# An opening in another order, half the matmuls for the row of maxima, and a second norm from a covariance

## The chip, the cores and the metric

The kernel runs on all 8 cores of one Trainium2 chip, one program with other data on each. A core has five engines with queues of their own: TensorE (PE in the profile; its weight loads are PEld) for matmuls, VectorE (DVE), ScalarE (ACT) and GpSimd (POOL) for the rest, and SyncE (SP), which here only issues transfers. Engines wait for each other by semaphores; each takes its instructions in the order of its queue. The metric is the time of one execution on the slowest core, in microseconds (us).

## The reference

A transformer block over 4 sequences of 1024 tokens, 128 channels wide, in float32. Attention has 16 heads of 64, is causal and scaled by 1/8; the FFN has 384 hidden units and integer weights that stand for multiples of 1/127:

```python
def norm(x):
    m, v = x.mean(-1, keepdims=True), x.var(-1, keepdims=True)
    return (x - m) / sqrt(v + 1e-5)

x1 = x + norm(attention(norm(x)))        # q, k, v, causal softmax, then @ wo.T
out = x1 + norm(ffn(norm(x1)))           # (silu(gate) * up) @ w_down.T
```

## The kernel before

**Shares.** Two cores share one sequence: each takes 512 of its 1024 queries (`ROWS`, every second one, as 4 blocks of 128) and all keys. There is no exchange between cores.

**Precision.** Each operand of a product is held as two float16 parts, a high one and a low remainder, and each product is three matmuls: high by high, low by high, high by low (L552 to L554 for projections). So most steps are a pair: ScalarE copies a result out of PSUM as the high part, then VectorE takes the remainder as the low part (L990).

**What a head needs.** The softmax takes a maximum of each query's row first. "s" multiplies the high parts of queries and keys, one bank of 512 scores at a time (L649, L651), in five banks a head, two buffers in turn; VectorE reduces each to a column of maxima (L1013) and combines them in `neg_max` (L1021, L1026). "m" turns these columns into a row: four matmuls of a column, broadcast over 128, with an identity (L589) put 4x128 values into one bank, and one ScalarE copy of 1x512 (L865) takes them as an extra row of the stacked queries, by which the next product subtracts the maximum. "st" then makes the transposed scores in five slots (L672 to L675, `st_ps`, two buffers); ScalarE takes the exponential twice, as float32 `p_f` (L882) and as float16 `p_hi` (L885); the difference `p_lo` is taken on GpSimd (L1196) or, for the slots in `DVE_LO`, on VectorE (L1035). "pv" multiplies with V (L704 to L708), and VectorE divides (L1043, L1047). Pairs of heads are turned ("o") and multiplied with the output weights into `y_ps` (L753 to L756). In the last head the products with V go slot by slot ("slot", L727).

**Order.** One list, `ITEMS`, sets the order on TensorE, ScalarE and GpSimd, and `ITEMS_DVE` that on VectorE. Both are an opening written by hand (`START`, `START_DVE`), a loop in which scores run some slots ahead, and an end written by hand (`LAST_SCORES` and what follows). `FIRST_BANKS` gives the PSUM banks of the first small tasks.

**Opening.** SyncE's queue loads x, the identity, masks and weights; ScalarE's queue issues the loads of the first columns of wk, wq and wv. x is normed, turned (L546) with warming matmuls on zeros between (L578, and `WARM_KEYS` two more, L602), and split into `xT_hi` and `xT_lo`. The first pair of heads has its projections stacked twice ("kd", "qd", in halves of the keys), then come head 2's and 3's ("k", "q") and the first values ("v"). Head 1's low halves pass through a staging tile and GpSimd (L1204). GpSimd also scales and splits the weights, three steps for each set (L1185, L1187, L1189).

**Tail.** y is normed and added to the own rows: statistics (L945), aggregate (L952), padding (L955), the power -1/2 on GpSimd (L1156), centring (L1079), scaled sum x1 (L1087). Then x1 is normed the same way to `x1n` (ScalarE L906, VectorE L1097), turned, split (L911, L1102), and goes through gate and up (L793, L794), silu and down (L803, L809) to z. z is normed and added to x1 (L1079, L1087) and stored. Meanwhile `KEEP_WARM` matmuls on zeros (L815) run on TensorE. The lines that the tail's variance hangs on are

```python
def x1_stats(m):
    dve.wait_ge(x1_done, m + 1)
    stats(4 + m, [x1[:, 2 * m + c, :] for c in range(2)])
```

## Time and profile before

| | us |
|---|---|
| median of 3 runs | 163.01 (162.31 to 163.27) |
| the profiled execution | 162.53 |
| its span, slowest core (core 0) | 160.7 |
| spans of the 8 cores | 159.1 to 160.7 |

| engine, core 0 | busy us | share | instructions |
|---|---|---|---|
| PE | 145.4 | 90% | 2009 |
| DVE | 132.2 | 82% | 337 |
| ACT | 125.1 | 78% | 263 |
| POOL | 108.4 | 67% | 160 |

The profile is of one execution: the span is from the first to the last instruction on a core, and what lies between it and the execution's own time is outside the program's instructions. Busy shares are averages over stages with different limits, so stretches of the trace are read apart.

### The profile page before, as it was taken

To read this page: it belongs to the slowest core of one execution; us is meant where nothing else is said; L and a number is where in the kernel's file an instruction comes from. 1 tells how busy PE (TensorE), PEld (TensorE's weight loads), DVE (VectorE), ACT (ScalarE), POOL (GpSimd) and SP (SyncE) were. 2 spreads that over 40 slices of the span, in tenths; PEclk is the share of its full clock that TensorE was granted. 3 is DMA by queue.
4 is the path that set the end of the run, shared out by engine and by line. 5 is a ranking of instruction groups with operands and counts; after the bars stand their busy time and mean duration, and the time that the engine had idled before them with its cause. 6 is when DMAs were issued, how large, how long until landed. Compare 5 with 4: busy or idle time off the path is not lost.

```text
span 160.7 us, 5321 instructions; the slowest of 8 cores (159.1 to 160.7 us)
## 1 busy us (share of the span) xinstructions
PE 145.4 (90%) x2009; PEld 107.6 (67%) x2009; DVE 132.2 (82%) x337; ACT 125.1 (78%) x263; POOL 108.4 (67%) x160
## 2 busy tenths in 40 slices
...
GB/s 132 224 188 278 147 158 184 194 117 159 179 139 158 187 119 0 213 150 4 52 214 102 4 119 218 26 4 166 197 4 6 0 4 4 0 4 0 0 0 65
DMA packets 12425, 16.56 MB, mean 103 GB/s; under 512 B 1712, under 2 KB 7984, under 8 KB 12400
## 3 DMA queue, kind: packets, MB, share of 16 engines
...
q8 instruction: 16, 0.26, 0.8%
q10 hardware_dynamic: 432, 0.20, 0.4%
...
HBM read 5.60 MB, written 0.26 MB: 36 GB/s over the span
## 4 chain that ended last, share of the span: by engine, by line
PE 58%; DVE 15%; ACT 10%; issue 7%; POOL 5%; DMA 3%; SPq 0%; DVEq 0%; ACTq 0%; POOLq 0%
PE st_ps L672 8%; PE st_ps L674 6%; PE o_ps L708 5%; PE o_ps L704 5%; PE o_ps L705 5%; PE s_ps L649 4%; PE misc_ps L552 4%; PE misc_ps L553 3%; PE misc_ps L554 3%; DMA x_sb<-xk 3%; ACT p_hi L885 3%; PE s_ps L651 3%; DVE part_max L1013 3%; PE misc_ps L546 2%; DVE bst L945 2%
## 5 line engine op out<-in xcount | busy, mean ns | idle before, releaser
L1196 POOL TENSOR_TENSOR p_lo<-p_f,p_hi 128x448 f16<-128x448 f32 (+1 forms) x67 | 71.2, 1075 | 19.5 <-ACT p_hi L885 19.3
L1013 DVE TENSOR_REDUCE part_max<-s_ps 128x1 f32<-128x512 f32 (+1 forms) x80 | 53.6, 683 | 5.4 <-PE s_ps L651 5.0
L882 ACT ACTIVATE p_f<-st_ps 128x448 f32<-128x448 f32 (+1 forms) x80 | 46.3, 579 | 6.9 <-PE st_ps L675 6.1
L885 ACT ACTIVATE p_hi<-st_ps 128x448 f16<-128x448 f32 (+1 forms) x80 | 46.6, 582 | 0.0
L672 PE MATMUL st_ps<-qs_all,ks_all 128*128 128x512 f16 (+7 forms) x128 | 33.4, 289 | 1.9 <-ACT p_hi L885 1.2
L705 PE MATMUL o_ps<-v_ext,p_hi 128*128 128x64 f16 x300 | 32.9, 193 | 0.0
L704 PE MATMUL o_ps<-v_ext,p_hi 128*128 128x65 f16 x300 | 32.8, 192 | 0.0
L708 PE MATMUL o_ps<-v_ext,p_lo 128*128 128x65 f16 x300 | 29.8, 194 | 0.0
L674 PE MATMUL st_ps<-qs_all,ks_all 65*128 65x448 f16 (+6 forms) x112 | 29.5, 277 | 0.0
L704 PEld LDWEIGHTS o_ps<-v_ext,p_hi 128*128 128x128 f16 x300 | 27.9, 98 | 1.6
L705 PEld LDWEIGHTS o_ps<-v_ext,p_hi 128*128 128x128 f16 x300 | 26.1, 97 | 2.4
L708 PEld LDWEIGHTS o_ps<-v_ext,p_lo 128*128 128x128 f16 x300 | 24.0, 97 | 0.0
L675 PE MATMUL st_ps<-qs_all,ks_all 128*128 128x64 f16 x128 | 23.7, 194 | 0.0
L649 PE MATMUL s_ps<-ks_all,qs_all 128*128 128x512 f16 (+1 forms) x64 | 20.4, 327 | 1.0 <-DVE part_max L1013 1.0
L675 PEld LDWEIGHTS st_ps<-qs_all,ks_all 128*128 128x128 f16 x128 | 12.7, 100 | 5.4 <-issue 0.2
L1156 POOL TENSOR_TENSOR rstd<-veps,minus_half 128x2 f32<-128x2 f32 (+1 forms) x8 | 6.4, 794 | 14.7 <-DVE veps L955 14.7
L651 PE MATMUL s_ps<-ks_all,qs_all 128*128 128x128 f16 x128 | 15.1, 220 | 0.2 <-DVE part_max L1013 0.2
L672 PEld LDWEIGHTS st_ps<-qs_all,ks_all 128*128 128x128 f16 x128 | 12.1, 99 | 4.5 <-ACT p_hi L885 2.5
L990 DVE SCALAR_TENSOR_TENSOR v_ext<-misc_ps,v_ext 128x512 f16<-128x512 f32 x15 | 10.2, 686 | 4.2 <-ACT v_ext L870 4.2
L651 PEld LDWEIGHTS s_ps<-ks_all,qs_all 128*128 128x128 f16 x128 | 10.1, 97 | 2.4 <-DVE part_max L1013 0.4
L674 PEld LDWEIGHTS st_ps<-qs_all,ks_all 65*128 65x128 f16 x112 | 11.0, 98 | 0.8
L1035 DVE TENSOR_TENSOR p_lo<-p_f,p_hi 128x448 f16<-128x448 f32 (+1 forms) x13 | 10.0, 771 | 1.7 <-ACT p_hi L885 1.7
...
## 6 DMA issues: line engine op xcount, KB each, us to landing
...
```

Source lines behind the costliest of these rows:

```text
L649: last = mm(o[:, 0:full * P], q[:, 0, rows], k[:, 0, t0 * P:(t0 + full) * P], start=True, stop=True)
L651: last = mm(o[:, (t - t0) * P:(t - t0 + 1) * P], q[:, 1 + t % 2, rows], k[:, 1, t * P:(t + 1) * P], start=True, stop=True)
L672: mm(o, k[:, 0, key], q[:, 0, q0:ROWS], start=True, stop=False)
L674: mm(o[:, GROUP:], k[0:HEAD + 1, 1, key], q[0:HEAD + 1, 3, q1:ROWS], start=False, stop=False)
L675: last = mm(o[:, 0:GROUP], k[:, 1, key], q[:, 3, q0:q1], start=False, stop=True)
L704: mm(o, chunk(p_hi, t), value(t)[:, HEAD:2 * HEAD + 1], start=start, stop=False)
L705: mm(o[:, 0:HEAD], chunk(p_hi, t), value(t)[:, 0:HEAD], start=False, stop=False)
L708: return mm(o, chunk(p_lo, t), value(t)[:, HEAD:2 * HEAD + 1], start=False, stop=stop)
L882: nc.scalar.activation(p_f[:, j, 0:SLOT_WIDTH[j]], scored, ACT.Exp)
L885: nc.scalar.activation(slot_part(p_hi, h, j), scored, ACT.Exp).then_inc(exp_done, 1)
L1013: nc.vector.tensor_reduce(part_max[:, h % 2, cols], s_ps[:, n % 2, 0:len(parts) * keys].rearrange("p (i k) -> p i k", k=keys), AX_X, ALU.m ...
L1196: gp.tensor_tensor(slot_part(p_lo, h, j), p_f[:, j, 0:SLOT_WIDTH[j]], slot_part(p_hi, h, j), ALU.subtract).then_inc(lo_done["pool"], 1)
```

## The change

**Opening.** The first two banks of head 0's scores come after four of the six stacked projections instead of after all, and the other banks are laid between the keys of head 1 and the projections of heads 2 and 3. Where a key or query projection needs the low half of x, that matmul is now last, and only it waits for it (`product3_low_last`). The scores wait for the halves they use and no more. The two warming matmuls before the keys are gone and one of the 22 at the start. The first wq and wv loads move from ScalarE's queue to SyncE's, and ScalarE's and GpSimd's first weight steps are in another order.

On TensorE, from the first keys' successors to the first banks of scores (L552 to L554 before and L587 to L590 after are projections, L649 and L690 scores). Before:

```order
L552 MATMUL y_ps<-xT_hi,w_twice_hi 128x512
L553 MATMUL y_ps<-xT_lo,w_twice_hi 128x512
L554 MATMUL y_ps<-xT_hi,w_twice_lo 128x512
L552 MATMUL misc_ps<-xT_hi,w_twice_hi 128x512
L553 MATMUL misc_ps<-xT_lo,w_twice_hi 128x512
L554 MATMUL misc_ps<-xT_hi,w_twice_lo 128x512
L552 MATMUL misc_ps<-xT_hi,w_twice_hi 128x512
L553 MATMUL misc_ps<-xT_lo,w_twice_hi 128x512
L554 MATMUL misc_ps<-xT_hi,w_twice_lo 128x512
L649 MATMUL s_ps<-ks_all,qs_all 128x512 x2
L552 MATMUL st_ps<-xT_hi,w_hi 128x512
```

After:

```order
L587 MATMUL y_ps<-xT_hi,w_twice_hi 128x512
L588 MATMUL y_ps<-xT_hi,w_twice_lo 128x512
L590 MATMUL y_ps<-xT_lo,w_twice_hi 128x512
L690 MATMUL s_ps<-ks_all,qs_all 128x512 x2
L587 MATMUL misc_ps<-xT_hi,w_twice_hi 128x512
L588 MATMUL misc_ps<-xT_hi,w_twice_lo 128x512
L590 MATMUL misc_ps<-xT_lo,w_twice_hi 128x512
L587 MATMUL misc_ps<-xT_hi,w_twice_hi 128x512
L588 MATMUL misc_ps<-xT_hi,w_twice_lo 128x512
L590 MATMUL misc_ps<-xT_lo,w_twice_hi 128x512
L690 MATMUL s_ps<-ks_all,qs_all 128x256
L692 MATMUL s_ps<-ks_all,qs_all 128x128 x6
```

The first scores stand two projections earlier, and the next banks follow two projections later.

**Row of maxima.** `neg_max` holds zeros but for two columns, 64 apart, in each of two blocks of 128, so that one matmul turns two columns at once: its result has one maximum row in partition 0 and one in partition 64. Two matmuls take the place of four, and two copies of 256 values that of one of 512: ScalarE takes the middle half from partition 64, VectorE the outer quarters from partition 0. Both are waited for by the first transposed scores of the head and by the bank's next user.

On VectorE, from the key copy to the low halves behind head 0's maxima. Before:

```order
L987 SCALAR_TENSOR_TENSOR qs_all<-o_ps,qs_all 64x512
L996 COPY qs_all<-qs_all 64x1024
L1013 TENSOR_REDUCE part_max<-s_ps 128x1 x3
L1013 TENSOR_REDUCE part_max<-s_ps 128x2
L1021 TENSOR_SCALAR neg_max<-part_max 128x1
L1013 TENSOR_REDUCE part_max<-s_ps 128x1
L1021 TENSOR_SCALAR neg_max<-part_max 128x1
L1026 TENSOR_SCALAR neg_max<-part_max 128x1 x2
L990 SCALAR_TENSOR_TENSOR k_lo<-st_ps,k_hi 128x512 x2
```

After:

```order
L1084 TENSOR_REDUCE part_max<-s_ps 128x1
L1067 COPY qs_all<-qs_all 64x1024
L1084 TENSOR_REDUCE part_max<-s_ps 128x1 x2
L1084 TENSOR_REDUCE part_max<-s_ps 128x2
L1094 TENSOR_SCALAR neg_max<-part_max 128x1
L1084 TENSOR_REDUCE part_max<-s_ps 128x1
L1094 TENSOR_SCALAR neg_max<-part_max 128x1
L1099 TENSOR_SCALAR neg_max<-part_max 128x1 x2
L1058 SCALAR_TENSOR_TENSOR qs_all<-o_ps,qs_all 64x512
L1044 CAST qs_all<-st_ps 1x2x128
L1084 TENSOR_REDUCE part_max<-s_ps 128x1
```

The first maximum stands ahead of the query copy, the query's low half (L1058) behind the maxima, and behind that the new copy (L1044).

**Splits.** The six slots 2 of heads 0, 2, ... 10 leave `DVE_LO`, so GpSimd takes them.

**End of attention.** In `LAST_SCORES` the products of head 14 stand earlier, and the first slot of head 15 ahead of its last scores. `KEEP_WARM` goes from (23, 4, 1) to (20, 4, 1).

**Tail.** The own rows' statistics are taken on VectorE in heads 12 and 13, and GpSimd centres them (`xoc`) there. The variance of x1 is then put together: own variance, plus twice the covariance of own rows and y times y's rstd, plus y's part; the covariance is one product with an accumulated output for each block (L1164). x1n comes from `u_sum` (y times rstd plus `xoc`), a shift and a bias; the whole x1 is formed later (L1206). GpSimd takes one power for four values where it took two. z is centred on ScalarE (with the sign turned), and the last sum has its second operand reversed (L1215).

On VectorE, from the statistics of y on. Before:

```order
L945 BN_STATS bst<-y_ps 128x6 x2
L952 BN_AGGR mv<-bst 128x2 x2
L955 TENSOR_SCALAR veps<-mv 128x2
L945 BN_STATS bst<-y_ps 128x6 x2
L1079 TENSOR_SCALAR yn<-y_ps,mv 128x128 x2
L952 BN_AGGR mv<-bst 128x2 x2
L955 TENSOR_SCALAR veps<-mv 128x2
L1087 SCALAR_TENSOR_TENSOR x<-yn,rstd,xo_sb 128x128 x2
L1079 TENSOR_SCALAR yn<-y_ps,mv 128x128 x2
L945 BN_STATS bst<-x 128x6 x2
L1087 SCALAR_TENSOR_TENSOR x<-yn,rstd,xo_sb 128x128 x2
L952 BN_AGGR mv<-bst 128x2 x2
```

After:

```order
L996 BN_STATS bst<-y_ps 128x6 x2
L1164 SCALAR_TENSOR_TENSOR yn,twice_cov<-y_ps,xoc 128x128
L1003 BN_AGGR mv<-bst 128x2 x2
L1009 TENSOR_SCALAR veps<-mv 128x2
L1164 SCALAR_TENSOR_TENSOR yn,twice_cov<-y_ps,xoc 128x128
L996 BN_STATS bst<-y_ps 128x6 x2
L1164 SCALAR_TENSOR_TENSOR yn,twice_cov<-y_ps,xoc 128x128
L1003 BN_AGGR mv<-bst 128x2 x2
L1173 TENSOR_SCALAR half_var<-mv,rstd,twice_cov 128x1 x2
L1009 TENSOR_SCALAR veps<-mv 128x2
L1181 TENSOR_SCALAR veps<-half_var,rstd,own_var 128x1 x2
L1164 SCALAR_TENSOR_TENSOR yn,twice_cov<-y_ps,xoc 128x128
```

Centring and sums (L1079, L1087) and the statistics of x1 are gone from the front; covariances (L1164) and steps on single columns (L1173, L1181) stand there.

```diff
-DVE_LO = {(h, 2) for h in range(0, 11, 2)} | {(HEADS - 2, j) for j in (2, 3)} | {(HEADS - 1, j) for j in range(NS)}
+DVE_LO = {(HEADS - 2, j) for j in (2, 3)} | {(HEADS - 1, j) for j in range(NS)}
...
-WARM_UP = 22
+WARM_UP = 21
...
-WARM_KEYS = 2
-KEEP_WARM = (23, 4, 1)
+KEEP_WARM = (20, 4, 1)
...
-    misc_items(("x", 0, 0), ("x", 1, 0), ("kd", 0, 0), ("kd", 0, 1), ("qd", 0, 0), ("kd", 1, 0), ("kd", 1, 1))
-    + misc_items(("qd", 1, 0)) + [("s", 0, 0), ("s", 0, 1)] + misc_items(("k", 1, 0)) + [("s", 0, 2)]
...
+    misc_items(("x", 0, 0), ("x", 1, 0), ("kd", 0, 0), ("kd", 0, 1), ("qd", 0, 0), ("kd", 1, 0)) + [("s", 0, 0), ("s", 0, 1)]
+    + misc_items(("kd", 1, 1), ("qd", 1, 0)) + [("s", 0, 2), ("s", 0, 3)] + misc_items(("k", 1, 0)) + [("s", 0, 4)]
...
 LAST_SCORES = (
-    [("st", LAST, 0), ("st", LAST, 1), ("pv", LAST - 1, 0), ("st", LAST, 2), ("st", LAST, 3), ("pv", LAST - 1, 1)]
-    + [("st", LAST, 4), ("pv", LAST - 1, 2), ("pv", LAST - 1, 3), ("end", LAST, 0)]
+    [("st", LAST, 0), ("st", LAST, 1), ("pv", LAST - 1, 0), ("pv", LAST - 1, 1), ("st", LAST, 2), ("pv", LAST - 1, 2)]
+    + [("st", LAST, 3), ("slot", LAST, 0), ("st", LAST, 4), ("pv", LAST - 1, 3), ("end", LAST, 0)]
 )
...
+OWN = {("st", HEADS - 4, i): ("stats", i) for i in range(BLOCKS)} | {("st", HEADS - 3, 0): ("moments", 0)}
+OWN_CENTRE = ("st", HEADS - 3, 2)
...
             sp.dma_start(ident[:, :], ident_in).then_inc(const_in, 16)
+            for w in FIRST_WEIGHTS[1:]:
+                sp.dma_start(w_raw[:, w, 0, :], (wq, wk, wv)[w][:, 0:P]).then_inc(w_first_in[w], 16)
...
+            def product3_low_last(o, stationary, moving, wait_low):
+
+                (sh, sl), (mh, ml) = stationary, moving
+                mm(o, sh, mh, start=True, stop=False)
+                mm(o, sl, mh, start=False, stop=False)
+                wait_low()
+                return mm(o, sh, ml, start=False, stop=True)
...
-                    for c, i in enumerate(MAX_ORDER):
-                        last = mm(bank[:, i * P:(i + 1) * P], neg_max[:, u % 2, c:c + 1].to_broadcast([P, P]),
-                                  ident16[:, :], start=True, stop=True)
+                    for c in (0, 2):
+                        last = mm(bank[:, (2 - c) // 2 * P:(4 - c) // 2 * P],
+                                  neg_max[:, u % 2, c // 2, :], ident16[:, :], start=True, stop=True)
...
                     pe.wait_ge(misc_hi, misc_at("m", h, 0) + 1)
+                    pe.wait_ge(m_by_dve, h + 1)
...
-                    nc.scalar.copy(qs[(u // 2) % K_BUFS][u % 2][HEAD:HEAD + 1, 3, :],
-                                   misc_bank(n)[HEAD:HEAD + 1, :]).then_inc(misc_hi, 1)
+                    wait_m_dst(act, u)
+                    nc.scalar.copy(m_dst(u, slice(P, 3 * P)), misc_bank(n)[HEAD:HEAD + 1, 0:2 * P]
+                                   ).then_inc(misc_hi, 1)
...
+            def outer_maxima(h):
+
+                n = misc_at("m", h, 0)
+                dve.wait_ge(misc_filled, n + 1)
+                wait_m_dst(dve, h)
+                to = m_dst(h, slice(0, 4 * P)).rearrange("p (b c) -> p b c", c=P)
+                nc.vector.tensor_copy(to[:, 0::3, :], misc_bank(n)[0:1, 0:2 * P].rearrange("p (b c) -> p b c", c=P)
+                                      ).then_inc(m_by_dve, 1)
...
+            def covariance(i):
+
+                stt(out=yn[:, i, :], in0=y_tok(i // 2)[i % 2], scalar=2.0 / DIM, in1=xoc[:, i, :], op0=ALU.mult,
+                    op1=ALU.mult, accum_out=twice_cov[:, i:i + 1]).then_inc(cov_done, 1)
+
+            def partial_variance(m):
+
+                dve.wait_ge(rstd_done[2 + m], 1)
+                dve.wait_ge(cov_done, 2 * m + 2)
                 for c in range(2):
...
+                    i, r = 2 * m + c, rstd[:, 2 + m, c:c + 1]
+                    last = ts(half_var[:, i:i + 1], mv[:, 2 + m, c, 1:2], r, twice_cov[:, i:i + 1], ALU.mult, ALU.add)
+                last.then_inc(half_var_done, 1)
...
+            def centre_own():
+
+                pool.wait_ge(own_moments_done, 1)
+                gp.tensor_tensor(xoc[:, :, :], xo_sb[:, 0:BLOCKS, :],
+                                 own_mv[:, :, 0].unsqueeze(2).to_broadcast([P, BLOCKS, DIM]), ALU.subtract
+                                 ).then_inc(own_centred, 1)
...
+            make_rstd(2, 2)
+            pool.wait_ge(veps_done[3], 1)
+            pool.wait_ge(veps_done[4], 1)
+            gp.tensor_tensor(rstd[:, 3:5, 0:2], veps[:, 3:5, 0:2], minus_half[:, :].rearrange("p (a b) -> p a b", b=2),
+                             ALU.pow).then_inc(rstd_done[3], 1)
```

## Rows read from the trace of the kernel before

**Rows 1.** The spans of cores 0 and 1, with their mean granted clock.

```profile
core 0: 160.7 us, clock 0.982
core 1: 160.4 us, clock 0.984
```

**Rows 2.** Windows of the opening, cores 0 and 1: length, busy (count) per engine, PEclk, DMA.

```profile
core 0: us, PE busy (x) PEld busy (x) DVE busy (x) ACT busy (x) POOL busy (x), PEclk, DMA share, GB/s
...
21.50:25.00 3.50, 3.07 (x18) 2.03 (x17) 1.56 (x4) 2.45 (x5) 2.71 (x6) 0.54 0.76 173
...
21.50:25.00 3.50, 2.79 (x28) 2.12 (x29) 2.77 (x6) 2.57 (x6) 3.35 (x8) 1.00 0.67 155
```

**Rows 3.** TensorE's timeline, core 1: start, us, engine, line, operation, count, [idle before].

```profile
11.16 0.59 PE L602 MATMUL s_ps<-zeros 128*128 128x512 f16 x2
...
12.74 0.39 PE L552 MATMUL st_ps<-xT_hi,w_twice_hi 128*128 128x512 f16 x1 [0.34 <-DVE xT_lo L990]
...
16.14 0.60 PE L649 MATMUL s_ps<-ks_all,qs_all 128*128 128x512 f16 x2
...
21.80 0.38 PE L672 MATMUL st_ps<-qs_all,ks_all 128*128 128x512 f16 x1 [0.33 <-DVE k_lo L990]
...
27.37 0.38 PE L589 MATMUL y_ps<-ident,neg_max 128*128 128x128 f16 x4 [0.20 <-DVE neg_max L1026]
...
29.48 0.38 PE L672 MATMUL st_ps<-qs_all,ks_all 128*128 128x512 f16 x1 [0.78 <-ACT qs_all L865]
```

**Rows 4.** VectorE's timeline, core 1.

```profile
11.99 0.69 DVE L990 SCALAR_TENSOR_TENSOR xT_lo<-misc_ps,xT_hi 128x512 f16<-128x512 f32 x1 [0.52 <-ACT xT_hi L870]
...
16.01 0.54 DVE L996 COPY qs_all<-qs_all 64x1024 f16<-64x1024 f16 x1
16.57 1.89 DVE L1013 TENSOR_REDUCE part_max<-s_ps 128x1 f32<-128x512 f32 x3
...
24.27 1.31 DVE L1013 TENSOR_REDUCE part_max<-s_ps 128x1 f32<-128x512 f32 x2 [0.73 <-PE s_ps L651]
```

**Rows 5.** A window of the body, core 0: PE, PEld, DVE, ACT, POOL, PEclk.

```profile
31.00:136.40 105.40, 102.79 (x1686) 82.97 (x1685) 92.29 (x207) 98.08 (x207) 81.67 (x109) 1.00 0.44 100
```

**Rows 6.** The waits of the body, core 0: us in total, times, longest.

```profile
POOL p_lo L1196 <- ACT p_hi L885: 17.7, 27, 2.6
```

**Rows 7.** Single lines, core 0: ns min/median/max, first and last start us.

```profile
L589 PE MATMUL misc_ps<-ident,neg_max x56: 217/218/219, 36.7 to 128.8; 128*128 128x128 f16 x56
...
L865 ACT CAST qs_all<-misc_ps x14: 577/577/577, 37.7 to 130.1; 1x512 f16<-1x512 f32 x14
...
L1035 DVE TENSOR_TENSOR p_lo<-p_f,p_hi x13: 612/627/1228, 30.9 to 137.2; 128x448 f16<-128x448 f32 x12, 128x512 f16<-128x512 f32 x1
...
L1196 POOL TENSOR_TENSOR p_lo<-p_f,p_hi x67: 1032/1037/1523, 23.2 to 131.7; 128x448 f16<-128x448 f32 x52, 128x512 f16<-128x512 f32 x15
```

**Rows 8.** Groups by line and shape, core 0: busy us, mean ns.

```profile
L1189 POOL TENSOR_TENSOR w_lo<-w_raw,w_hi 128x128 f16<-128x128 f32 x21 | 9.0, 431 | 1.8
...
L1156 POOL TENSOR_TENSOR rstd<-veps,minus_half 128x4 f32<-128x4 f32 x2 | 2.1, 1030 | 0.5 <-DVE veps L955 0.5
...
L1047 DVE TENSOR_TENSOR o_n<-o_ps,recip 128x256 f32<-128x256 f32 x15 | 6.4, 425 | 0.9
```

**Rows 9.** TensorE's waits from 130 to 142 us, core 0.

```profile
PE st_ps L672 <- ACT p_hi L885: 0.8, 2, 0.5
```

**Rows 10.** The timeline of the tail, core 0.

```profile
141.60 0.49 DVE L945 BATCH_NORM_STATS2 bst<-y_ps 128x6 f32<-128x128 f32 x2 [0.77 <-PE y_ps L756]
...
146.28 0.70 POOL L1156 TENSOR_TENSOR rstd<-veps,minus_half 128x2 f32<-128x2 f32 x1 [1.57 <-DVE veps L955]
...
147.07 0.40 ACT L906 ACTIVATE x1n<-x1c,rstd 128x128 f32<-128x128 f32 x1 [5.18 <-POOL rstd L1156]
...
149.20 0.28 PE L793 MATMUL s_ps<-x1T_hi,fT 128*128 128x256 f16 x1
...
156.94 0.60 DVE L1079 TENSOR_SCALAR zn<-misc_ps,mv 128x128 f32<-128x128 f32 x2
...
157.46 1.13 DVE L1087 SCALAR_TENSOR_TENSOR out_sb<-zn,rstd,x 128x128 f32<-128x128 f32 x4
```

More of the change, by code:

```diff
@@ new lines, in sums @@
+            def sums(m):
+                for c in range(2):
+                    i, r = 2 * m + c, rstd[:, 2 + m, c:c + 1]
+                    last = ts(shift[:, i:i + 1], mv[:, 2 + m, c, 0:1], r, None, ALU.mult)
+                last.then_inc(shift_done, 1)
+                for c in range(2):
+                    i, r = 2 * m + c, rstd[:, 2 + m, c:c + 1]
+                    last = stt(out=u_sum[:, i, :], in0=y_tok(m)[c], scalar=r, in1=xoc[:, i, :], op0=ALU.mult, op1=ALU.add)
+                last.then_inc(u_done, 1)
```

233 lines of the change are left out of this document (147 added, 86 removed).

## The prediction

> **What bounds the kernel now.** I read the spans first [rows 1]: 160.7 us on core 0, 160.4 on core 1. The profiled execution took 162.53, so 1.8 us lie outside the slowest span, and the median of the runs, 163.01, is 0.5 above it. The windows of the opening [rows 2] show that cores 0 and 1 are late for different reasons: core 0 has TensorE at a granted clock of 0.54, near the lower of its two levels (1.2 GHz), from 21.5 to 25 us; core 1 is at 1.00 there. I take core 1 as the base: it has no drop of the clock in it, and it is 0.3 us from the slowest.
>
> Then the program is read in four stretches, by what comes last in each. **Opening**, to head 1's first transposed scores at 29.48: a relay between engines. TensorE's rows [rows 3] show two warming matmuls at 11.16, the second projection waiting until 12.74 for the low half of x, the first scores at 16.14 after five projections, and head 1's transposed scores waiting at 29.48 for ScalarE's copy of the row of maxima. VectorE's rows [rows 4] show the first maximum at 16.57, and later a maximum that waits for its scores. **Body**, 31 to 136.4: TensorE is busy for 102.79 of 105.40 us [rows 5], at the full clock, ScalarE for 98.08, VectorE for 92.29, GpSimd for 81.67. The bound is TensorE's stream, with 2.6 us of waits in it. **Last scores**: TensorE waits 0.8 us for p_hi [rows 9]. **Tail**, from 141.60: nearly one chain through VectorE and GpSimd [rows 10].
>
> **Opening.** Two 128x512 warming matmuls go: they take 0.59 together, so the projections behind them start 0.43 sooner [rows 3]. (The one of 22 that goes at the start lies ahead of x and costs nothing.) The second projection needs x's low half, ready at 11.99+0.69=12.68 [rows 4], but now only for its last matmul, and ends near 13.0. A projection takes 0.65 to 0.68 (five in 12.74 to 16.14), so the query projection is filled at 13.65; its high copy on ScalarE takes about 0.6, and the first scores start near 14.4 instead of 16.14. On VectorE the two low halves of the keys (0.69 each) and the key copy (about 0.5, as the query's) come first: the first maximum starts near 14.9 instead of 16.57. From there VectorE does five maxima (three take 1.89 [rows 4]), the query copy of 0.54 that used to lie ahead, and four small steps, some 0.5: TensorE's row of maxima at about 19.1. The query's low half (0.69) and VectorE's half of the new copy follow, so head 0's transposed scores start near 20.3 instead of 21.80 [rows 3].
>
> Two ways lead from there to head 1's transposed scores. By ScalarE: it needed 7.68 (21.80 to 29.48) for head 0's ten exponentials, the copies of v and the row; with the row's copy shorter by 0.2, 20.3+7.5=27.8. By VectorE: from the first maximum to the row of head 1 it was 27.37-16.57=10.80; now 1.6 more lies in it (query copy, its low half, row copy), less a part of waits like the 0.73 at 24.27 [rows 4]: 14.9+12.4-0.5=26.8 for the row, and 28.0 with the 1.2 that the copy and the scores need behind it. Both give 27.8 to 28.4. Taken: **-1.4**; bounds -0.8 (the waits stay, and others come) and -2.0 (they vanish).
>
> Loads: two first weights leave ScalarE's queue for SyncE's, behind x and the identity and ahead of the second weights. Nothing of x is queued behind them, and the second weights come a few transfers later, for projections of head 1 that now also come later. Taken at 0; if the first query weights came late, the query projection would, and the gain shrinks by as much.
>
> **Row of maxima.** Four 128x128 matmuls become two. Four take 0.38 and one 0.218 [rows 3, 7], a pitch of 0.054; two fewer in each of 14 heads are 1.5 us of TensorE's stream. ScalarE's copy of 0.58 [rows 7] becomes half as wide, off the path, though ScalarE releases p_hi. VectorE gains a copy of 2x128 values in one partition. The trace has no such copy. From below its cost is nothing, from above 0.69, a pass over a 128x512 bank [rows 4]; I take 0.4, by the 128x256 pass of 0.425 [rows 8]. It stands in VectorE's queue ahead of the next maximum, and a late maximum holds TensorE's next bank of scores. VectorE gets 14 x 0.4 = 5.6 and about 1.8 for the statistics of the own rows (two take 0.49 [rows 10]), and loses six splits of at least 0.63, 3.8: 3.6 more on 92.29, which fits in 105. So TensorE keeps most of the 1.5, less new waits: **-0.9**, bounds 0 and -1.5.
>
> **Splits.** Six of VectorE's splits (0.63 in the median, up to 1.23) go to GpSimd, at 1.04 each [rows 7]. GpSimd is busy for 81.67 of 105.40 [rows 5] and waits 17.7 us for p_hi [rows 6]; 6.2 more fit. A pair of heads lasts 14.9 us (105.40 over the 14.2 heads in it, twice); GpSimd then owes ten splits and up to three sets of weights, each of three steps none longer than 0.43 [rows 8], about 1.1: 10 x 1.075 + 3.4 = 14.1. It fits by 0.8 us a pair, so the cost is taken as 0. The Trainium skill, "GPSIMD Engine Reference", 4.1 "Engine selection", speaks against this edit: two-input elementwise work belongs on VectorE, with GpSimd about twice as slow. The rows agree on the size (1.04 against 0.63); with all six differences on the path the sum would be 2.5 us worse, about 161.1.
>
> **Last scores.** Products with V move ahead of scores that waited for p_hi, and the last head's first slot ahead of its last scores. **-0.6** of the 0.8 [rows 9], bounds 0 and -0.8.
>
> **Tail.** Until now x1's variance was taken from x1; now it is the own rows' variance plus a covariance plus y's variance, so the power needs no x1. Between 141.60 and the power at 146.28 [rows 10] VectorE loses two pairs of centrings and two pairs of sums (0.52 a pair, as 156.94 to 157.46), a pair of statistics and one of aggregates (0.7): 2.8. It gains three products with accumulation (0.26 each by the same pitch) and four tiny steps, 0.5 with their waits on each other: 1.3. The power starts near 144.8, takes 1.03 for four values where two took 0.70 [rows 8, 10], and one more small step (the bias) follows on VectorE: x1n starts near 146.1 instead of 147.07. ScalarE's second x1n stands ahead of its first x1T copy and waits for the second sums: 0.4 lost again. Gate-up: -0.5. An accumulating product is not in the trace: from below it costs no more than a plain pass, from above a 128x512 pass of 0.69, 0.4 more on each of three, 1.2. I take the plain pass, since it reads the same bank and writes the same tile. The Trainium skill, "ScalarE: Activation LUTs", "What ACT_TABLE_LOAD costs", gives about 0.09 us for each per-partition operand of an activation; x1n's has one more than the 0.40 one in [rows 10], and by that 0.1 to 0.2 of this gain goes.
>
> At the end four centrings of z leave VectorE for ScalarE, which is idle there: the first pair stood ahead of the second statistics (0.52), the second, at 156.94, ahead of the first results at 157.46 [rows 10]. The second power then runs from about 156.6 to 157.3, and the last two results end near 157.95 instead of 157.46+1.13=158.59: -0.6. The four whole x1 on VectorE lie beside gate-up. GpSimd's centring of the own rows (128x512, some 1.1 like a split) is in head 13, where it has no weights left: 0; without that cover it would be 1.1. Tail **-1.1**, bounds +0.1 (-1.1 and the 1.2 of accumulation) and -1.7.
>
> **Sum.** -1.4-0.9-0.6-1.1 = -4.0 on core 1: 156.4; with 1.8 outside 158.2; with most of the median's 0.5, **158.6**. Core 0 gains the same, so it stays the slower by its 0.3 unless its drop goes too; that lies within the rounding.
>
> **Rivals.**
> 1. *VectorE comes late.* The copies cost 0.69, or fall ahead of maxima that TensorE waits for: the body's 0.9 is lost and 0.3 of the opening: 159.8. For: VectorE would be over 90% busy in the body. Against: TensorE's waits there are 2.6 us in all, so few of them can be VectorE's now.
> 2. *The clock drops further.* Warming matmuls go and the opening is another. If the slowest core has one more stretch like core 0's in [rows 2], where it got through 18 matmuls while core 1 got through 28, it loses ten at 0.10 (2.79/28), 1.0 us: 159.6. Against: the new order keeps TensorE supplied sooner.
> 3. *The tail doesn't shorten*: 0.4 more for each accumulation: 159.8.
> 4. *GpSimd becomes the bound*, and the kernel slower. Place: heads 1 to 12, six pairs, where the weights are made. A pair binds when a split's mean passes (14.9-3.4)/10 = 1.15 us, against 1.075 now; each 0.01 more costs 0.1 a pair, 0.6 in all. At 1.24 the time is 158.6+5.4=164.0. For: single splits took 1.52 [rows 7]. Against: the median is 1.037, and the wait of 17.7 us. The rule on engine selection above stands on this side.
> 5. *More than the sum*: 2.0 in the opening, 1.4 in the body: 157.5.
>
> **How the numbers follow.** Forecast 0.55 (157.8 to 159.4), rival 1 0.15, rival 2 0.10, rival 3 0.06, rival 4 0.05, rival 5 0.09. The range, 157.2 to 160.6, holds all but rival 4, the far end of 5 and mixtures of the first three. About 0.5%, 0.8 us, is what a measurement of this kernel can tell from no change; only rival 4 and a pile of the others end above 162.2. Faster 0.93, same 0.03, slower 0.04.
>
> **What would show it.** On core 1: head 0's first maximum near 14.9, head 1's transposed scores near 28.0. In the body TensorE as busy as now with 28 matmuls fewer, GpSimd's wait for p_hi down to about 12 us and not to 0. In the tail 7.1 us from the first statistics of y to gate-up instead of 7.6, and results that follow the second power of z at once. The forecast is wrong if TensorE's waits in the body pass 4 us, if a core shows a second stretch at half the clock, or if the power of four starts later than 3.6 us after those statistics.

## The result and the profile after

The changed kernel takes 161.93 us in the median of 20 runs (160.42 to 164.18), the kernel before, beside it, 162.95; the ratio is 0.9922 [0.9895, 0.9948]. It is faster by 0.8%, but by 1.0 us where 4.4 were forecast (163.01 to 158.6), and 161.93 lies 1.3 above the end of the range, 160.6. The profiled execution took 161.99, with a span of 160.2. In some of the later executions half of the cores show a granted clock of 0.81 to 0.89 in windows between 44 and 52 us, and stages are then read from the other half.

The spans come first. These are four of the eight cores after, with their mean granted clock; before, all lay between 159.1 and 160.7 [rows 1]:

```profile
core 1: 156.6 us, clock 0.989
core 2: 160.2 us, clock 0.980
...
core 5: 156.8 us, clock 0.993
core 6: 160.1 us, clock 0.983
```

Cores 2 and 6 are 3.5 us later than 1 and 5, so in this execution the change hit some cores and not others; in the next execution core 6, late here, ends at 155.7. The table cuts the program at the starts of TensorE's first 128x512 transposed scores of heads 1, 2, 4 and 15, the end of the last y, gate-up, and VectorE's end (us):

| stage | before, core 1 | after, core 1 | after, core 2 |
|---|---|---|---|
| first transpose of x to head 1 | 20.48 | 18.60 | 18.60 |
| head 1 to 2 | 8.99 | 8.79 | 8.79 |
| head 2 to 4 | 13.79 | 14.03 | **17.23** |
| head 4 to 15 | 78.55 | 78.72 | 78.74 |
| head 15 to the end of y | 10.36 | 9.45 | 9.45 |
| y to gate-up | 7.64 | 7.78 | 7.78 |
| gate-up to the last result | 9.39 | 8.81 | 8.80 |

One stage carries the whole difference between the cores: before, heads 2 to 4 took 13.8 on every core, after, 14.0 to 17.4. TensorE's timeline there, core 2, and three windows of it (the columns are those of [rows 2]):

```profile
41.60 0.58 PE L690 MATMUL s_ps<-ks_all,qs_all 128*128 128x512 f16 x1 [2.24 <-DMA qs_all<-q_hi]
41.98 0.26 PE L750 MATMUL o_ps<-v_ext,p_hi 128*128 128x65 f16 x1
```

```profile
36.00:40.00 4.00, 3.31 (x37) 2.64 (x37) 3.45 (x11) 3.44 (x9) 3.65 (x6) 1.00 1.08 250
40.00:44.00 4.00, 2.40 (x21) 1.65 (x22) 1.57 (x3) 1.16 (x3) 1.51 (x2) 0.66 1.08 223
44.00:48.00 4.00, 4.00 (x67) 3.17 (x65) 2.78 (x6) 2.92 (x7) 2.07 (x2) 0.91 0.17 51
```

The scores of head 4 wait 2.24 us for a transfer, the stacking of head 4's queries (`qs_all<-q_hi`). In the window of the wait the granted clock is 0.66, between its two levels (1.2 and 2.4 GHz), and a 128x65 matmul takes 0.26 where it takes 0.19 on core 1. In the two windows up to 44 us the DMA engines are fully busy (1.08). The stage is 3.4 us longer than before; 2.24 of that is the wait, and the other 1.2 falls where the clock is 0.66 and 0.91.

By core, from 0 to 7, the wait is 1.9, 0.5, 2.2, 1.6, 1.5, 1.1, 2.2 and 2.0 us. The clock falls on cores 2 and 6 alone, the two slowest. Cores 0 and 7 wait nearly as long and stay at 1.00, and their stage (15.54 and 15.64) is longer than before by no more than the wait. The window of the wait on core 0:

```profile
40.00:44.00 4.00, 2.47 (x49) 2.15 (x50) 2.87 (x7) 2.31 (x6) 2.00 (x3) 1.00 0.98 227
```

SyncE's queue shows what the stacking stands behind (issue time, core 2); before:

```profile
28.77 0.59 SPq L492 DMA_DIRECT2D w_raw<-wo  x1
33.63 0.62 SPq L508 DMA_DIRECT2D ks_all<-k_hi  x1
...
36.06 0.62 SPq L518 DMA_DIRECT2D qs_all<-q_hi  x1
```

After:

```profile
30.37 0.59 SPq L520 DMA_DIRECT2D w_raw<-wo  x1
31.83 0.62 SPq L536 DMA_DIRECT2D ks_all<-k_hi  x1
...
34.35 0.82 SPq L546 DMA_DIRECT2D qs_all<-q_hi  x1
```

`w_raw<-wo` is the load of the output weights, 512 KB, issued behind the stackings of heads 2 and 3; `ks_all<-k_hi` is the first stacking of heads 4 and 5, and the `qs_all<-q_hi` shown is the last of head 4's to land. Before, the first follows 4.86 us behind the load, and the load lands in 6.0 us; now it follows 1.46 us behind, and the load takes 8.6. The `qs_all<-q_hi`, of 64 KB, landed 3.4 us after its issue and now lands after 7.1. The load isn't alone: right ahead of it, in every variant, stand 640 KB for the third set of stacked buffers (`qs_all<-aux_q`, `ks_all<-aux_k`). Counted from the core's first transpose (8.19 before, 8.66 after), the load is issued 1.1 us later (20.58, 21.71), behind stackings that come later in the new opening, and the stackings behind it 2.3 earlier (25.44, 23.17), since head 1's scores and with them the next projections come earlier. By core the first stacking now follows the load by 2.0, 2.4, 1.5, 2.2, 2.3, 2.4, 2.1 and 1.9 us (before, by 4.6 to 6.3): cores 1 and 5, with the longest distance, wait least, and core 2, with the shortest, waits 2.2. No line of the load is in the diff.

The other stages answer to the forecast's steps. The opening on core 1 [rows 3, 4]:

```profile
13.28 0.60 PE L690 MATMUL s_ps<-ks_all,qs_all 128*128 128x512 f16 x2
...
13.79 0.69 DVE L1084 TENSOR_REDUCE part_max<-s_ps 128x1 f32<-128x512 f32 x1
...
19.29 0.38 PE L718 MATMUL st_ps<-qs_all,ks_all 128*128 128x512 f16 x1
...
25.63 0.27 PE L626 MATMUL misc_ps<-ident,neg_max 128*128 128x128 f16 x2 [0.85 <-DVE neg_max L1099]
...
26.83 0.38 PE L718 MATMUL st_ps<-qs_all,ks_all 128*128 128x512 f16 x1
```

The first scores start at 13.28, the first maximum at 13.79, the transposed scores of heads 0 and 1 at 19.29 and 26.83. The row of maxima of head 1 still waits 0.85 for VectorE. Core 0's stretch with a clock of 0.54 [rows 2] is gone; its window of 21.5 to 25 us is now as follows, and no other core falls below 1.00 there:

```profile
21.50:25.00 3.50, 3.50 (x42) 2.99 (x41) 2.81 (x6) 3.24 (x8) 2.71 (x5) 1.00 0.36 83
```

GpSimd's wait for `p_hi` on core 0 falls from 17.7 [rows 6] to:

```profile
POOL p_lo L1321 <- ACT p_hi L926: 13.0, 21, 1.6
```

The tail, core 1 [rows 10]:

```profile
137.86 0.50 DVE L996 BATCH_NORM_STATS2 bst<-y_ps 128x6 f32<-128x128 f32 x2 [0.77 <-PE y_ps L802]
...
138.27 0.27 DVE L1164 SCALAR_TENSOR_TENSOR yn<-y_ps,xoc 128x128 f32<-128x128 f32 x1
138.47 0.08 DVE L1164 DVE_READ_ACCUMULATOR yn<-y_ps,xoc 128x1 f32 x1
...
140.85 1.01 POOL L1375 TENSOR_TENSOR rstd<-veps,minus_half 128x4 f32<-128x4 f32 x1 [1.17 <-DVE veps L1181]
...
141.90 0.45 DVE L1173 TENSOR_SCALAR half_var<-mv,rstd,twice_cov 128x1 f32<-128x1 f32 x2 [0.22 <-POOL rstd L1375]
142.39 0.45 DVE L1181 TENSOR_SCALAR veps<-half_var,rstd,own_var 128x1 f32<-128x1 f32 x2
142.76 0.20 DVE L1199 TENSOR_SCALAR bias<-shift,rstd 128x1 f32<-128x1 f32 x1
...
143.00 0.49 ACT L948 ACTIVATE x1n<-u_sum,bias,rstd 128x128 f32<-128x128 f32 x1 [4.86 <-DVE bias L1199]
...
144.34 0.49 ACT L948 ACTIVATE x1n<-u_sum,bias,rstd 128x128 f32<-128x128 f32 x1 [0.84 <-DVE bias L1199]
...
145.60 0.28 PE L839 MATMUL s_ps<-x1T_hi,fT 128*128 128x256 f16 x1
...
152.95 0.64 DVE L1215 SCALAR_TENSOR_TENSOR out_sb<-zn,rstd,x 128x128 f32<-128x128 f32 x2
153.79 0.61 DVE L1215 SCALAR_TENSOR_TENSOR out_sb<-zn,rstd,x 128x128 f32<-128x128 f32 x2 [0.20 <-POOL rstd L1281]
```

From the statistics of y (137.86) the power of four values starts after 2.99 us, x1n after 5.14 (before 5.47, 141.60 to 147.07) and gate-up after 7.74. The results (152.95) stand right behind VectorE's last padding, and the last pair 0.2 behind the second power.

### The profile page after: what moved, and what is told of

Same layout as the page of the kernel before. It is cut to its first block, busy times and chain, and to the rows that moved or that the text cites. A ratio compares the mean times of both kernels' runs of the same rounds, so it can differ in the third digit from the quotient of the medians.

```text
span 160.2 us, 5332 instructions; the slowest of 8 cores (156.6 to 160.2 us)
## 1 busy us (share of the span) xinstructions
PE 144.6 (90%) x1971; PEld 106.4 (66%) x1971; DVE 135.0 (84%) x362; ACT 123.2 (77%) x267; POOL 115.0 (72%) x167
## 4 chain that ended last, share of the span: by engine, by line
PE 62%; DVE 16%; ACT 8%; issue 5%; DMA 4%; POOL 1%; POOLq 0%; SPq 0%; DVEq 0%; ACTq 0%
PE st_ps L718 8%; PE st_ps L720 6%; PE s_ps L690 5%; PE s_ps L809 5%; PE o_ps L754 4%; DMA qs_all<-q_hi 4%; PE o_ps L750 4%; PE o_ps L751 4%; DVE part_max L1084 4%; PE s_ps L692 3%; PE misc_ps L587 3%; ACT p_hi L926 2%; PE misc_ps L590 2%; PE misc_ps L588 2%; DVE v_ext L1061 2%
## 5 line engine op out<-in xcount | busy, mean ns | idle before, releaser
L1321 POOL TENSOR_TENSOR p_lo<-p_f,p_hi 128x448 f16<-128x448 f32 (+1 forms) x73 | 77.1, 1074 | 15.1 <-ACT p_hi L926 14.9
L750 PE MATMUL o_ps<-v_ext,p_hi 128*128 128x65 f16 x300 | 33.5, 194 | 0.0
L751 PE MATMUL o_ps<-v_ext,p_hi 128*128 128x64 f16 x300 | 33.5, 194 | 0.0
L754 PE MATMUL o_ps<-v_ext,p_lo 128*128 128x65 f16 x300 | 30.3, 195 | 0.0
L750 PEld LDWEIGHTS o_ps<-v_ext,p_hi 128*128 128x128 f16 x300 | 28.2, 99 | 1.7
L751 PEld LDWEIGHTS o_ps<-v_ext,p_hi 128*128 128x128 f16 x300 | 26.5, 98 | 2.4
L690 PE MATMUL s_ps<-ks_all,qs_all 128*128 128x512 f16 (+1 forms) x64 | 20.9, 332 | 3.0 <-DMA qs_all<-q_hi 2.2
L692 PE MATMUL s_ps<-ks_all,qs_all 128*128 128x128 f16 x128 | 14.9, 218 | 0.2 <-DVE part_max L1084 0.2
L1281 POOL TENSOR_TENSOR rstd<-veps,minus_half 128x2 f32<-128x2 f32 (+1 forms) x6 | 5.0, 834 | 11.7 <-DVE veps L1009 10.6
L1061 DVE SCALAR_TENSOR_TENSOR k_lo<-misc_ps,k_hi 128x512 f16<-128x512 f32 x13 | 8.9, 688 | 3.4 <-ACT k_hi L911 3.4
L1061 DVE SCALAR_TENSOR_TENSOR v_ext<-misc_ps,v_ext 128x512 f16<-128x512 f32 x13 | 8.9, 685 | 2.6 <-ACT v_ext L911 2.6
```

What stands on the lines that cost most here:

```text
L690: last = mm(o[:, 0:full * P], q[:, 0, rows], k[:, 0, t0 * P:(t0 + full) * P], start=True, stop=True)
L692: last = mm(o[:, (t - t0) * P:(t - t0 + 1) * P], q[:, 1 + t % 2, rows], k[:, 1, t * P:(t + 1) * P], start=True, stop=True)
L750: mm(o, chunk(p_hi, t), value(t)[:, HEAD:2 * HEAD + 1], start=start, stop=False)
L751: mm(o[:, 0:HEAD], chunk(p_hi, t), value(t)[:, 0:HEAD], start=False, stop=False)
L754: return mm(o, chunk(p_lo, t), value(t)[:, HEAD:2 * HEAD + 1], start=False, stop=stop)
L1321: gp.tensor_tensor(slot_part(p_lo, h, j), p_f[:, j, 0:SLOT_WIDTH[j]], slot_part(p_hi, h, j), ALU.subtract).then_inc(lo_done["pool"], 1)
```

## The experiments

### Is it the load?

My theory: the load of the output weights ahead of head 4's stackings costs the gain, and moved behind them (it isn't needed before head 4) the kernel comes near the forecast. Rivals: the stackings are late for their own reasons (the new order), or the slow cores are slow by the clock alone. Five kernels test this. **wo_late** issues the load with the next group, behind the stackings of heads 4 and 5, and its first use moves from head 2 to head 4:

```diff
-OUTPUT_WEIGHTS = {("st", 2, 2): 0, ...
+OUTPUT_WEIGHTS = {("st", 4, 0): 0, ...
...
                 if u == 1:
                     spare(2)
-                    sp.dma_start(w_raw[:, 3, :, :]..., wo).then_inc(w_in[3], 16)
                 elif u == 2:
+                    sp.dma_start(w_raw[:, 3, :, :]..., wo).then_inc(w_in[3], 16)
```

> The changed kernel with one load moved: the 512 KB of output weights are issued after the stackings of heads 4 and 5 instead of ahead of them, and ScalarE's and VectorE's first step on them goes from head 2 to head 4. Theory (collision): the earlier opening brings those stackings onto this load, TensorE waits 0.5 to 2.2 us for head 4's queries, and the idle time lowers the clock behind it. Then head 2's to head 4's transposed scores take 13.6 to 13.9 us on every core (now 14.0 to 17.2), the slowest span is near 157.2 and the time near 159. Rival 1 (the stackings are late by themselves, six transfers of about 0.6 us in SyncE's queue): the wait stays, 161.5 to 162. Rival 2 (the clock falls by itself in this stretch): granted clocks of 0.66 stay in 40 to 48 us on some cores and the slowest span stays over 159.5.

Measured: 159.28, ratio 0.9775 [0.9732, 0.9818]. No core waits for the stacking, heads 2 to 4 take 13.4 on all, and the spans lie within 1 us of each other:

```profile
core 1: 156.3 us, clock 0.990
core 2: 156.1 us, clock 0.995
...
core 5: 157.0 us, clock 0.991
```

In two of its six executions one core still ends some 4 us behind the others (161.0 and 160.4); neither was profiled, so what held it is open. The same kernel again, on other chips: 159.26 (0.9792 [0.9751, 0.9832], **late_again**) and 160.50 beside a before of 163.94 (0.9781 [0.9666, 0.9897], **late_act**, planned as late_act2 below, but its edit left the copies as they were).

> The base again (the changed kernel with the output weights late), beside the next one on the same chip: 159.0 to 159.6 where the chip is like the first one, ratio 0.973 to 0.982.

**wo_twice** loads the same 512 KB a second time at the place of after, by two more issues of 256 KB into tiles that are unused until the tail:

```diff
                     sp.dma_start(w_raw[:, 3, :, :]..., wo).then_inc(w_in[3], 16)
+                    sp.dma_start(yn[:, :, :]..., wo[:, 0 * P:4 * P]).then_inc(again_in, 16)
+                    sp.dma_start(x1n[:, :, :]..., wo[:, 4 * P:8 * P]).then_inc(again_in, 16)
...
+            dve.wait_ge(again_in, 32)
```

> The changed kernel with the same 512 KB loaded a second time, into two tiles that are unused until the tail, at the same place in SyncE's queue. Collision: another 512 KB at about 200 GB/s are 2.6 us more ahead of the stackings, so TensorE's wait for head 4's queries grows by 1.5 to 3 us on all cores, and the time to 163.5 to 165. Rival 1: the queue's issuing grows by two issues of 0.6 only, the wait by about 0 to 1 us: 162 to 163. Rival 2: unchanged, 162.

Measured: 164.08, ratio 1.0070 [1.0035, 1.0105]. TensorE's waits between 30 and 62 us (total, times, longest), core 3, and its windows:

```profile
PE s_ps L693 <- DMA qs_all<-q_hi: 2.8, 1, 2.8
```

```profile
40.00:44.00 4.00, 1.32 (x16) 1.12 (x17) 2.05 (x7) 1.27 (x4) 1.98 (x2) 0.73 1.08 236
44.00:48.00 4.00, 4.00 (x36) 2.85 (x34) 1.60 (x3) 2.27 (x5) 1.03 (x1) 0.50 0.33 92
```

1.6 us have become 2.8, and the clock in these windows is 0.73 and 0.50. Cores 0, 4 and 5 also wait 2.8, and their clock stays at 1.00. The wait grows on six cores, by 0.9 to 2.5 us. On core 2 it is 1.4 for 2.2, and core 7 has none, as a stacking of its opening came 3.6 us late, which no run explains.

**wo_half** loads 256 KB at the old place and 256 KB late, so the queue holds as many issues there as in after, and half the bytes:

```diff
-                    sp.dma_start(w_raw[:, 3, :, :]..., wo).then_inc(w_in[3], 16)
+                    sp.dma_start(w_raw[:, 3, 0:4, :]..., wo[:, 0:4 * P]).then_inc(w_in[3], 16)
                 elif u == 2:
+                    sp.dma_start(w_raw[:, 3, 4:8, :]..., wo[:, 4 * P:8 * P]).then_inc(wo_rest, 16)
```

> The changed kernel with half of the output weights (256 KB) issued where all stood, and the other half behind the stackings of heads 4 and 5. SyncE's queue has one issue there, as in the changed kernel, and half the bytes. Collision by bytes: 256 KB at about 200 GB/s are 1.3 us less ahead of the stackings, so waits of 0.5 to 2.2 us fall to 0 to 0.9, head 2 to head 4 takes 13.4 to 14.4 us (14.0 to 17.2 with all), and the time is 159.3 to 160.3. If the issue and not the bytes delays the stackings, nothing changes: 14.0 to 17.2, 161.5 to 162.

Measured: 159.26, ratio 0.9787 [0.9750, 0.9825]. Core 0 is the worst; cores 1 and 4 wait 0.7 and 0.8, the others not at all:

```profile
PE s_ps L692 <- DMA qs_all<-q_hi: 1.3, 1, 1.3
```

None, half, whole and twice the bytes give longest waits of 0, 1.3, 2.2 and 3.6 us. Half and whole have one issue each at that place, so it is the bytes, not the issue. The first use of the weights stays in head 2 here, so its move in wo_late isn't what removed the wait. **before_wo_late** is the same edit in the kernel before, and **old_open** the changed kernel with the order and banks of before's opening (`START`, `START_DVE`, `FIRST_BANKS`); the warming matmuls, the loads and the order within a projection stay as changed:

```diff
-    ... ("qd", 0, 0), ("kd", 1, 0)) + [("s", 0, 0), ("s", 0, 1)]
-    + misc_items(("kd", 1, 1), ("qd", 1, 0)) + [("s", 0, 2), ("s", 0, 3)] ...
+    ... ("qd", 0, 0), ("kd", 1, 0), ("kd", 1, 1))
+    + misc_items(("qd", 1, 0)) + [("s", 0, 0), ("s", 0, 1)] ...
```

> The kernel before with the same load moved in the same way. Collision, as a thing that the change brought: no difference that can be measured, 162.5 to 163.4, since head 4's queries are not waited for there. If the load costs the kernel before something too, 1 us or more faster, under 162.

> The changed kernel with the opening's old order and banks (the first scores after all six stacked projections, head 1's keys as before); loads, row of maxima, splits, end and tail stay as changed. Collision: with the stackings 2 us later, the load is out of their way: head 2 to head 4 13.6 to 14 us on all cores, and the time is that of before less 0.9 at the last scores and 0.8 in the tail, 161 to 161.5. So the opening's 2 us would be worth next to nothing as they stand. Rival 1: the wait stays with the opening's gain gone, 163 to 164. If the opening kept its whole gain in the changed kernel, this one is 2 us slower than that, 164.

Measured: before_wo_late 162.69, ratio 1.0005 [0.9977, 1.0032]: moving the load brings the kernel before nothing (heads 2 to 4 take 0.25 less, 4 to 8 some 0.3 more). old_open 160.87, ratio 0.9913 [0.9879, 0.9946]: heads 2 to 4 take 13.55 (one core 13.95, with 0.4 of wait). Two cores have the drop of the clock in the opening again, core 1 here:

```profile
21.50:25.00 3.50, 3.50 (x26) 2.49 (x25) 2.31 (x5) 2.74 (x6) 1.36 (x3) 0.61 0.63 148
```

So the new order of the opening brings nothing as it stands (0.9922 with it, 0.9913 without), and with the load out of its way 1.6 us by the medians (159.28 against 160.87) and 2.2 by the ratios (0.9775 against 0.9913). The collision needs the new order and the load at its old place together; with either alone no core waits more than 0.4.

### Why the body did not shorten

Two matmuls take 0.11 us less of TensorE's stream in each head (0.27 for 0.38), yet heads 8 to 15 went from 48.87 to 49.10 on core 1. Theory: VectorE's copy (L1044) stands behind a maximum in its queue, and the head's first transposed scores wait for it. Rival: the time goes with the splits that moved to GpSimd. Both variants start from wo_late. **late_m_four** (run again as **best_m_four**) takes back the four matmuls and ScalarE's one copy; **late_act2** keeps the two matmuls, with both copies on ScalarE:

```diff
                     nc.scalar.copy(m_dst(u, slice(P, 3 * P)), misc_bank(n)[HEAD:HEAD + 1, 0:2 * P]
                                    ).then_inc(misc_hi, 1)
+                    to = m_dst(u, slice(0, 4 * P)).rearrange(...)
+                    nc.scalar.copy(to[:, 0::3, :], misc_bank(n)[0:1, 0:2 * P].rearrange(...)
+                                   ).then_inc(m_by_dve, 1)
...
-                if kind == "m":
-                    outer_maxima(u)
```

> The changed kernel with the output weights loaded late (159.28 us), and the row of maxima as before: four matmuls of 128x128 and one ScalarE copy of 1x512, none on VectorE. Theory (VectorE takes it back): head 4's to head 15's transposed scores took 79.0 us with two matmuls and would take 79.0 within 0.2 with four, since what TensorE saves in the two (0.11 a head) it waits for at the next scores, whose buffer VectorE frees later by its copy; time within 0.5 of 159.3. Rival (TensorE's stream is the bound, as predicted): 11 heads by 0.11 are 1.2 us more, 80.2, and the time 160.5.

> The base with the output weights late and the row of maxima as before (four matmuls, one copy). On the first cores of another chip its stages summed to 147.4 us from the first transpose to the end, where the base has 148.0. Expected 158.5 to 158.9 here, ratio 0.972 to 0.976. If the row's two matmuls help after all, 159.3 or more.

> The changed kernel with the output weights late, two matmuls for the row of maxima, and both copies on ScalarE (256 values each). In the base head 1 to head 2 takes 8.78 us and head 8 to head 15 49.10, with VectorE's copy behind its maxima and the first transposed scores behind the copy; with four matmuls and ScalarE's one copy it was 8.28 and 48.87. If the copy's place on VectorE is the cause, both fall here to 8.3 to 8.5 and 48.8 to 49.0, and the time is 0.4 to 0.8 below the base. If two copies on ScalarE (0.36 each against 0.58) cost as much, they stay at 8.78 and 49.10 or grow.

| | head 1 to 2 | 8 to 15 | median; ratio |
|---|---|---|---|
| before | 8.99 | 48.87 | |
| two matmuls, VectorE's copy (wo_late) | 8.78 | 49.10 | 159.28; 0.9775 [0.9732, 0.9818] |
| four matmuls, one copy (best_m_four) | 8.29 | 48.87 | 160.29; 0.9820 [0.9783, 0.9857] |
| two matmuls, both on ScalarE (late_act2) | 8.14 | 48.36 | 160.37; 0.9842 [0.9801, 0.9882] |

The first run of the four matmuls, late_m_four, has the same stages (8.29 and 48.87, and 78.9 from head 4 to 15 where 79.0 was expected) and a median of 160.43 on its chip. All three medians missed what was expected of them: 160.43 against 159.3 expected, 160.29 against 158.5 to 158.9, and 160.37 against 158.5 to 158.9. Heads 8 to 15 as one window, before and wo_late on core 1 and late_act2 on core 4 (columns of [rows 2]):

```profile
81.94:130.81 48.87, 48.17 (x812) 39.95 (x809) 41.50 (x98) 45.98 (x98) 38.78 (x47) 1.00 0.35 79
```

```profile
79.02:128.12 49.10, 47.93 (x797) 39.28 (x794) 43.77 (x110) 44.44 (x98) 41.67 (x51) 1.00 0.35 79
```

```profile
79.25:127.62 48.37, 47.70 (x792) 39.15 (x793) 40.73 (x102) 46.35 (x104) 41.28 (x51) 1.00 0.35 79
```

TensorE's idle time (length less busy) is 0.70 before, 1.17 in wo_late and 0.67 in late_act2. Around head 2's row, wo_late, core 1:

```profile
33.45 0.27 PE L626 MATMUL misc_ps<-ident,neg_max 128*128 128x128 f16 x2
...
34.34 0.68 DVE L1084 TENSOR_REDUCE part_max<-s_ps 128x1 f32<-128x512 f32 x1
...
34.44 0.36 ACT L906 CAST qs_all<-misc_ps 1x256 f16<-1x256 f32 x1
...
35.05 0.42 DVE L1044 CAST qs_all<-misc_ps 1x256 f16<-1x256 f32 x1
...
35.73 0.38 PE L718 MATMUL st_ps<-qs_all,ks_all 128*128 128x512 f16 x1
```

ScalarE's half is done at 34.80, but VectorE takes the queries' low half (33.75) and a maximum of 0.68 first; its copy ends at 35.47, and TensorE, out of products with V, starts the scores at 35.73. So the two matmuls are worth 0.51 in seven heads (48.87 to 48.36), VectorE's copy behind the maxima costs 0.74 (49.10 to 48.36), and the splits have no part in this stage: best_m_four has them on GpSimd and stands at 48.87 like before. The medians don't follow: late_act2's opening is 0.3 to 0.5 longer and heads 4 to 8 take 0.4 more (ScalarE has both copies there; that this is the cause wasn't tested), so as kernels the three can't be told apart.

### Splits, last scores and tail

**late_splits** puts the six splits back on VectorE (`DVE_LO` as before), in wo_late.

> As the base with the output weights late, and the six splits of the even heads 0 to 10 back on VectorE. If GpSimd were the body's bound with the six (rival 4 of the prediction), head 4 to head 15 would fall by 1 us or more from 79.0. If VectorE is the one that TensorE waits for, it grows by 0.2 to 1.5. If TensorE's stream alone sets it, nothing: 79.0 within 0.2, 159.3.

Measured: 161.59, ratio 0.9890 [0.9815, 0.9965], 1.1 above the 160.50 of wo_late on that chip (late_act); the intervals overlap, but the stages show the same: heads 1 to 2 9.53 for 8.78, heads 4 to 8 30.43 for 29.91 (heads 8 to 15 stay at 49.10). Another 0.4 comes ahead of gate-up, which no run explains. The move to GpSimd, taken at 0, is a gain, although a split takes 1.04 there and 0.63 on VectorE [rows 7]; GpSimd still waits 13.0 us for its input. The Trainium skill, "GPSIMD Engine Reference", 4.1 "Engine selection", puts two-input elementwise work on VectorE, with GpSimd about twice as slow. The rows show 1.65 times, and the measured time goes against that choice here.

**late_old_last** takes back `LAST_SCORES` and the place of the last head's first slot, in best_m_four.

> The same as the best so far, with the old order of the last scores. If that order is what the stage from head 15's scores to the last y matmul gained from (10.37 before, 9.45 after), it is 10.3 to 10.4 again. If the gain came from elsewhere (splits, own statistics), it stays at 9.4 to 9.6.

One run of 160.79: head 15 to the end of y takes 10.37 for 9.46, which is before's 10.36. The new order of the last scores is worth 0.9.

**late_tail** starts the second half's variance behind the first half's x1n, and gate-up of the first half ahead of the second transposes; here one warming matmul overwrites a part of gate-up's first results, so that part of the output is not computed; the steps are the same in kind and number.

```diff
             sums(0)
+            x1_norm(0)
             partial_variance(1)
             sum_variance(1)
-            x1_norm(0)
             sums(1)
...
```

> As the base with the output weights late, and in the tail the first bias and x1n put ahead of the second half's variance on VectorE (they stood behind four single-column steps of 0.9 us), ScalarE's first copy of the turned x1 ahead of its second x1n, and TensorE's first half of gate-up ahead of the second half's transposes. If those places in the queues are what took back the variance's gain, x1n starts 0.8 to 1.0 us sooner behind the statistics of y (5.1 now), gate-up 1.0 sooner (7.75 now), and the time is 0.5 to 1.0 us lower, 158.3 to 158.8. If the second half sets the end anyway, gate-up is sooner but the time stays at 159.3 within 0.3.

Measured: 160.74, ratio 0.9811 [0.9790, 0.9833]. y to the first transpose of x1 takes 4.88 for 5.73, and from there gate-up 1.67 for 2.05, but gate-up to z 7.73 for 6.04. TensorE's timeline, core 1:

```profile
144.69 0.28 PE L839 MATMUL s_ps<-x1T_hi,fT 128*128 128x256 f16 x1 [0.38 <-DVE x1T_lo L1221]
...
147.53 0.28 PE L839 MATMUL st_ps<-x1T_hi,fT 128*128 128x256 f16 x1 [0.92 <-DVE x1T_lo L1221]
```

The first half starts 1.2 earlier, and the second then waits 0.92 for its low part. Gate-up to the last result takes 10.48 for 8.80, so what the first half gains, the second loses, and 0.45 more.

**late_old_x1** is best_m_four with x1's variance taken from x1 again, as before, and z's centring left on ScalarE:

```diff
-            def partial_variance(m):
...
-            def sum_variance(m):
...
+            def x1_stats(m):
+                dve.wait_ge(x1_done, m + 1)
+                stats(4 + m, [x1[:, 2 * m + c, :] for c in range(2)])
...
```

> The same with x1's variance taken from x1 again, as before the change (no covariance, no own rows' statistics, GpSimd's centring gone, 23 warming matmuls), while z stays centred on ScalarE. From the last y matmul to gate-up it was 7.63 us before and is 7.78 with the covariance: if the covariance brings nothing because the second half's x1n sets the pace, this is 0.1 to 0.3 us faster than with it, 158.3 to 158.7. If the covariance is worth the 0.5 that was forecast, it is 0.5 slower, 159.2.

Measured: 159.05, ratio 0.9758 [0.9740, 0.9777]; y to gate-up 7.64, as before the change, for 7.78. The covariance brings nothing at the front. Gate-up to the last result stays at 8.80, so the gain there (9.39 before) doesn't hang on it. The median is 1.2 under best_m_four's on the same chip and the intervals part; the stages show only the 0.14, and no run explains the rest.

**best_two** adds late_act2's two matmuls and copies to that:

> Output weights late, x1's variance from x1, z centred on ScalarE, and the row of maxima by two matmuls with both copies on ScalarE. By the stages of the single runs on undisturbed cores: against the base, head 1 to 2 0.6 and head 8 to 15 0.7 shorter, the opening and head 4 to 8 0.4 longer each, y to gate-up 0.1 shorter: about 0.6 us under the base on the same chip, 158.5 if that has 159.1. If ScalarE becomes the bound with two copies, no faster than the base.

Measured: 158.88, ratio 0.9754 [0.9719, 0.9790], heads 8 to 15 in 48.31: the lowest median of the study, and faster than both kernels; from wo_late (0.9775) its interval doesn't part it.

## Why the prediction was wrong, point by point

**The step that failed** is the one on the loads, "Taken at 0". It followed the weights that change queue, and didn't ask what the earlier opening does to a transfer that stays. The load of the output weights and head 4's stackings came 3.4 us nearer to each other on core 2 (2.3 to 4.1 by core), and the second now lands late. wo_late, wo_twice and wo_half show it by removal, doubling and halving. It costs 2.65 us of the median (161.93 to 159.28) and 2.1 to 2.4 by the ratios (0.9922 to 0.9792 and 0.9775), and with it gone the kernel is 0.7 above the forecast of 158.6.

**The base** was a core, the metric is the slowest, and the sum took every core to gain the same. Core 1, on which the sum was made, came to 156.6 for 156.4, since it waits only 0.5. Even that is partly luck: its first transpose was 0.77 earlier in this execution, and its stages give -3.0, not -4.0. Core 2's stages add up to 149.4, as much as core 1's before (149.2).

**Opening**: -1.4 forecast, -1.9 measured on core 1 (20.48 to 18.60). The first maximum came at 13.79, not 14.9; 0.77 of that is the start. In the opening rival 2 went the other way: the stretch at half the clock of cores 0, 3 and 4 is gone in this execution, where the old order has it on two cores (old_open). But its lower clock came elsewhere, in heads 2 to 4 of the two slowest cores, at about its price (1.2 us on core 2 for 1.0), behind the wait that the prediction had at 0.

**Body**: -0.9 forecast, and nothing came: -0.2 from head 1 to 2, +0.2 from 4 to 15. The term for TensorE held in kind (late_act2: 0.51 in seven heads, where half of the 1.5 would be 0.75), and the copy was sized rightly, 0.416 for 0.4. What was missed is where it stands: the text named the maximum behind the copy, and the cost came from the maximum ahead of it. That is rival 1's case, by another queue position.

**Splits**: 0 forecast, a gain of about 1.1 measured (late_splits); in the body as a whole it doesn't show, beside the cost of the copy's place. GpSimd's wait fell to 13.0 on core 0 for the 12 forecast; rival 4 is out.

**Last scores**: -0.6 forecast, -0.9 measured (late_old_last), past the bound of -0.8, which was the whole of TensorE's wait there.

**Tail**: -1.1 forecast, -0.44 measured. The end is right, -0.58 for -0.6. The front is wrong, +0.14 for -0.5. The power came when it should (2.99 us after the statistics; 3.2 forecast, 144.8 less 141.60), and accumulation cost less than its upper bound, 0.277 and 0.083 for its second record. But between power and bias stand the second half's four single-column steps (141.90 to 142.76, 0.9), which the sum had not put there, and gate-up hangs on the second x1n behind them, as TensorE's queue has its transposes first. Rival 3 had the front gain nothing, but through the cost of the accumulation.
